# First tiles in new orders, and attention weights that multiply x1 before Wv does

## The edit

Two things are changed. First, attention: V is not computed any more. `gather` multiplies x1 (frames by channels, kept in three buffers) with the turned probabilities, a copy brings the product out of PSUM (`take_att`), and `attend` multiplies it with the centred Wv. The sums of the probabilities come from the Exps themselves (`accum_out`), and bv is added to h by GpSimd (`add_bias`). In the steps `down(d, 2)` now stands between `gather` and `attend`. Second, the orders of the first tiles: step 3 is written out too; turn_probs(1) and gather(1) go before up(0, 0); blur 4 goes into step 3; the Exps start batch by batch; a Gelu of one column is put ahead of gelu(0, 0). Some semaphore thresholds follow from the new orders and are left out here.

```diff
+            def add_bias(n):
+                pool.wait_ge(rows_in, 16)
+                pool.wait_ge(xh1_ready, n + 1)
+                nc.gpsimd.tensor_tensor(batches(h_all, n), batches(h_all, n), bv_sb.unsqueeze(1).to_broadcast([P, J, C]),
+                                        ALU.add).then_inc(biased, 1)
...
             def exps(t):
-                act.wait_ge(least_ready, t + 1)
                 if t >= 1:
                     act.wait_ge(probs_turned, t)
-                for j in TURN:
+                for n, j in enumerate(TURN):
+                    act.wait_ge(least_ready, J * t + n + 1)
                     nc.scalar.activation(probs[:, j], masked[:, j], ACT.Exp, bias=least[t % 2][:, j:j + 1],
-                                         scale=-1.0).then_inc(probs_ready, 1)
+                                         scale=-1.0, accum_out=sums[t % 2][:, j:j + 1]).then_inc(probs_ready, 1)
...
-            def take_v(p):
-                act.wait_ge(v_done, p + 1)
-                if p >= 2:
-                    act.wait_ge(attn_done, p - 1)
-                nc.scalar.activation(v_sb[p % 2][:, :, 0:C].rearrange("p (s i) c -> p i s c", s=2),
-                                     scores[:, 1, 2 * T:4 * T].rearrange("p (i s c) -> p i s c", i=2, s=2),
-                                     ACT.Copy).then_inc(v_ready, 1)
+            def take_att(t):
+                act.wait_ge(gathered, t + 1)
+                nc.scalar.activation(att_sb[:], mixed[:, 2 * T:4 * T], ACT.Copy).then_inc(att_ready, 1)
...
             take_u(0)
             take_w1(0)
-            take_w1(1)
             exps(0)
             take_probs(0)
             take_x1(1)
+            take_att(0)
+            take_w1(1)
             take_u(1)
-            take_v(1)
             exps(1)
+            take_probs(1)
             take_x2(0)
-            take_probs(1)
+            take_att(1)
+            nc.scalar.activation(gelu_warm[:], minus_half[:, 0:1], ACT.Gelu)
             gelu(0, 0)
             gelu(0, 1)
-            share_gap(0)
-            take_x1(2)
             gelu(0, 2)
             gelu(0, 3)
-            take_u(2)
+            take_x1(2)
             gelu(0, 4)
             gelu(0, 5)
+            take_u(2)
+            take_x2(1)
+            share_gap(0)
             gelu(0, 6)
             gelu(0, 7)
-            for k in range(3, TILES):
+            exps(2)
+            take_x1(3)
+            take_probs(2)
+            gelu(1, 0)
+            gelu(1, 1)
+            share_gap(1)
+            take_u(3)
+            for e in range(2, E):
+                gelu(1, e)
+            for k in range(4, TILES):
                 step(k)
...
+            def take_att(t):
+                dve.wait_ge(gathered, t + 1)
+                if t >= 1:
+                    dve.wait_ge(attn_done, t)
+                V.tensor_copy(att_sb[:], mixed[:, 2 * T:4 * T]).then_inc(att_ready, 1)
             def smallest(p):
                 dve.wait_ge(scores_done, p + 1)
...
+                for j in TURN:
+                    V.tensor_tensor_reduce(out=masked[:, j], in0=scores[:, j // 2, (j % 2) * T:(j % 2 + 1) * T], in1=mask[:],
+                                           scale=1.0, scalar=BEYOND, op0=ALU.add, op1=ALU.min,
+                                           accum_out=least[p % 2][:, j:j + 1]).then_inc(least_ready, 1)
+            def residual(t):
+                dve.wait_ge(probs_ready, J * (t + 1))
+                V.reciprocal(rsum[:], sums[t % 2][:]).then_inc(rsum_ready, 1)
+                dve.wait_ge(rsum_ready, t + 1)
+                dve.wait_ge(biased, t + 1)
+                dve.wait_ge(attn_done, t + 1)
                 for j in range(J):
-                    last = V.tensor_tensor_reduce(out=masked[:, j], in0=scores[:, j // 2, (j % 2) * T:(j % 2 + 1) * T], in1=mask[:],
-                                                  scale=1.0, scalar=BEYOND, op0=ALU.add, op1=ALU.min,
-                                                  accum_out=least[p % 2][:, j:j + 1])
-                last.then_inc(least_ready, 1)
-            def residual(t):
-                dve.wait_ge(attn_done, t + 1)
-                V.reciprocal(rsum[:], mixed[:].rearrange("p (j c) -> p j c", j=J)[:, :, C]).then_inc(rsum_ready, 1)
-                dve.wait_ge(rsum_ready, t + 1)
-                for j in range(J):
-                    last = V.scalar_tensor_tensor(out=h2_all[:, J * t + j], in0=mixed[:, j * T:j * T + C],
+                    last = V.scalar_tensor_tensor(out=h2_all[:, J * t + j], in0=mixed[:, j % 2 * T + j // 2 * C:j % 2 * T + (j // 2 + 1) * C],
                                                   scalar=rsum[:, j:j + 1], in1=h_all[:, J * t + j],
                                                   op0=ALU.mult, op1=ALU.add)
                 last.then_inc(h2_ready, 1)
...
                 choose(r)
-                if d > 0:
-                    combine(d, 0)
-                take_v(p)
+                combine(d, 0)
                 if live(o):
                     finish(o)
+                take_att(t)
                 residual(t)
                 weigh(r)
                 moments_2(t)
-                if d == 0:
-                    combine(d, 0)
                 combine(d, 1)
                 take_w(r)
                 scale_2(t)
...
-            take_v(0)
             pool_pairs(2)
             smallest(0)
+            take_w1_rest(0)
             take_even(2)
             pool_pairs(3)
-            take_w1_rest(0)
             residual(0)
             moments_2(0)
-            pool_z(2)
             smallest(1)
             scale_2(0)
             take_w1_rest(1)
-            pool_pairs(4)
+            pool_z(2)
             moments_1(2)
             variance_1(2)
-            take_even(3)
             dve.wait_ge(b1_part_ready, 1)
             V.tensor_reduce(b1_sum[:], b1_part[:], AX.X, ALU.add).then_inc(b1_sum_ready, 1)
             dve.wait_ge(b1_sum_ready, 1)
             V.tensor_tensor(b1_f[:], b1_sum[:], w1_cols_sb[:, E * C:E * C + E], ALU.add).then_inc(b1_ready, 1)
+            residual(1)
+            moments_2(1)
+            take_even(3)
+            pool_z(3)
+            scale_2(1)
+            moments_1(3)
+            variance_1(3)
             rank(0)
             choose(0)
-            residual(1)
-            moments_2(1)
-            pool_z(3)
             weigh(0)
-            scale_2(1)
+            pool_pairs(4)
             take_w(0)
-            take_v(2)
-            moments_1(3)
-            variance_1(3)
+            smallest(2)
+            rank(1)
             take_even(4)
-            smallest(2)
             pool_z(4)
-            for k in range(3, TILES):
+            choose(1)
+            moments_1(4)
+            variance_1(4)
+            take_att(2)
+            residual(2)
+            weigh(1)
+            moments_2(2)
+            combine(0, 0)
+            combine(0, 1)
+            take_w(1)
+            scale_2(2)
+            combine(0, 2)
+            combine(0, 3)
+            smallest(3)
+            for k in range(4, TILES):
                 step(k)
             rank(LAST - 1)
             choose(LAST - 1)
             combine(LAST - 2, 0)
+            take_att(LAST)
             residual(LAST)
             weigh(LAST - 1)
...
+            def centre_w1(half):
+                pe.wait_ge(w1_in, 16)
+                pe.wait_ge(h_ready, 1)
+                rows_of = slice(half * C, (half + 1) * C)
+                MM(hidden[half][:], centre_g[rows_of], w1_sb[rows_of], start=True, stop=True).then_inc(w1_centred, 1)
...
                 MM(scores[:, 0, 0:2 * T], wuv[:, 0], x1t[:], start=True, stop=True).then_inc(u_done, 1)
-                for i in range(2):
-                    last = MM(scores[:, 1, (2 + i) * T:(3 + i) * T], x1t[:, i * T:(i + 1) * T], wuv[:, 1], start=True, stop=True)
-                last.then_inc(v_done, 1)
             def score(p):
                 pe.wait_ge(u_ready, p + 1)
-                pe.wait_ge(v_ready, p + 1)
...
-            def attend(t):
+            def gather(t):
                 pe.wait_ge(probs_t_ready, t + 1)
-                pe.wait_ge(v_ready, t + 1)
                 if t == 0:
                     pe.wait_ge(wr_ready, 1)
                     pe.wait_ge(bias_ready, 1)
+                elif t == 1:
+                    pe.wait_ge(h2_ready, 1)
                 else:
                     pe.wait_ge(lg_ready, t)
-                for j in range(J):
-                    last = MM(mixed[:, j * T:j * T + C + 1], probs_t[:, j], v_sb[t % 2][:, j], start=True, stop=True)
+                for i in range(2):
+                    for s in range(2):
+                        last = MM(mixed[s * C:(s + 1) * C, (2 + i) * T:(3 + i) * T], xh1[t % 3][:, i, s], probs_t[:, 2 * s + i],
+                                  start=True, stop=True)
+                last.then_inc(gathered, 1)
+            def attend(t):
+                pe.wait_ge(att_ready, t + 1)
+                for i in range(2):
```

(147 more changed lines are left out.)

## The program it belongs to

```python
def tok(x, blur_kernel):
    x = _max_pool_same(x, 2, 1)
    x = depthwise_conv_3_taps(x, blur_kernel)
    return _max_pool_same(x, 2, 2)

def attn(x, Wq, bq, Wk, bk, Wv, bv):
    Q, K, V = x @ Wq + bq, x @ Wk + bk, x @ Wv + bv
    attn = jnp.einsum('bqd,bkd->bqk', Q, K) / jnp.sqrt(jnp.float32(dk))
    attn = causal * attn + (1.0 - causal) * -NEG_INF
    probs = jax.nn.softmax(attn, axis=2)
    return jnp.einsum('bqk,bkd->bqd', probs, V)

def ffn(x, gamma, beta, Wr, br, W1, b1, W2, b2):
    xn = (x - mu) * jax.lax.rsqrt(var + EPS) * gamma + beta
    logits = jnp.einsum('bsd,de->bse', xn, Wr) + br
    top_vals, top_idx = jax.lax.top_k(logits, 2)
    w_full = softmax(top_vals) at top_idx, zero elsewhere
    for e in range(8):
        h = jax.nn.gelu(xn @ W1[e] + b1[e], approximate=False)
        y = y + (h @ W2[e] + b2[e]) * w_full[..., e, None]
    return y

h = tok(x, blur_kernel)
h = h + attn(layernorm(h), ...)
h = h + ffn(layernorm(h), ...)
```

## Baseline

| | |
|---|---|
| time, median of 3 (lowest, highest) | 139.11 us (139.06, 139.40) |
| the profiled execution's own time | 139.29 us |
| its span | 137.5 us |
| TensorE matmul busy | 127.6 us (93%) |
| VectorE busy | 106.4 us (77%) |
| ScalarE busy | 86.4 us (63%) |
| GpSimd busy | 56.6 us (41%) |
| granted TensorE clock, mean | 0.996 |

### Its profile

The page is one execution under the profiler, slowest core; times in us unless marked ns, Lnnn a source line. Parts: engine busy times, 40 slices in busy tenths (PEclk is TensorE's granted clock), DMA queues, the critical chain, the costliest instruction groups (busy, mean ns, idle before and its releaser), DMA issues.

```text
span 137.5 us, 2550 instructions
## 1 busy us (share of the span) xinstructions
PE 127.6 (93%) x664; PEld 75.6 (55%) x664; DVE 106.4 (77%) x534; ACT 86.4 (63%) x157; POOL 56.6 (41%) x64
## 2 busy tenths in 40 slices
PE   6997999668799999999999999999999899979992
PEld 2474555246467554774486559545754555433462
DVE  3279888999968789598889979994987678674581
ACT  4012462539569775987898599779977895816300
POOL 3002632050263339522980595256027305443770
PEclk9999999999999999999999999999999999999998
DMA  3999600000038003810571094118204900865702
GB/s 72 331 207 396 247 5 0 0 5 0 0 114 198 2 10 114 191 38 5 156 159 38 5 217 88 41 35 232 48 1 118 226 6 12 200 148 161 182 5 76
DMA packets 9166, 14.05 MB, mean 102 GB/s; under 512 B 960, under 2 KB 3520, under 8 KB 9152
## 3 DMA queue, kind: packets, MB, share of 16 engines
q1 hardware_dynamic: 8432, 13.12, 35.5%
q10 hardware_dynamic: 720, 0.77, 2.3%
HBM read 12.70 MB, written 1.18 MB: 101 GB/s over the span
## 4 chain that ended last, share of the span: by engine, by line
PE 68%; issue 3%; DVE 3%; POOL 1%; ACT 1%; DVEq 0%; POOLq 0%
PE expert L916 20%; PE hidden L902 12%; PE hidden L903 9%; PE mixed L975 4%; PE scores L955 3%; PE mixed L987 3%; PE turned L928 2%; PE turned L963 2%; PE scores L943 2%; PE scores L945 2%; PE turned L1010 1%; PE scores L916 1%; PE mixed L1010 1%; PE turned L999 1%; PE scores L936 1%
## 5 line engine op out<-in xcount | busy, mean ns | idle before, releaser
L481 ACT ACTIVATE g_sb<-hidden,b_f 128x512 f32<-128x512 f32 x64 | 40.6, 685 | 19.1 <-PE hidden L903 19.0
L916 PE MATMUL expert<-g_sb,w_b 128*64 128x512 f32 x120 | 30.4, 610 | 0.5 <-DVE yw L704 0.5
L902 PE MATMUL hidden<-x2t,w_hi 128*128 128x512 f32 x64 | 29.0, 454 | 0.6 <-ACT g_sb L481 0.4
L903 PE MATMUL hidden<-x2t,w_lo 128*128 128x512 f32 x64 | 25.2, 394 | 0.0
L704 DVE SCALAR_TENSOR_TENSOR yw<-expert,w_b,w_bc 128x512 f32<-128x512 f32 x30 | 22.0, 747 | 3.8 <-PE expert L916 3.5
L357 POOL TENSOR_TENSOR rstd<-ve,minus_half 128x4 f32<-128x4 f32 x8 | 8.1, 1010 | 33.4 <-DVE ve L643 33.4
L902 PEld LDWEIGHTS hidden<-x2t,w_hi 128*128 128x128 f32 x64 | 12.1, 189 | 14.9 <-issue 13.7
L375 POOL TENSOR_TENSOR y<-yw 128x512 f32<-128x512 f32 x8 | 10.3, 1287 | 10.2 <-DVE split L654 8.3
L337 POOL TENSOR_TENSOR rstd<-ve,minus_half 128x4 f32<-128x4 f32 x8 | 8.1, 1014 | 11.2 <-DVE ve L602 11.2
L903 PEld LDWEIGHTS hidden<-x2t,w_lo 128*128 128x128 f32 x64 | 12.1, 190 | 0.8
L916 PEld LDWEIGHTS expert<-g_sb,w_b 128*64 128x64 f32 x120 | 6.8, 135 | 10.3 <-issue 7.1
(11 more groups left out here) (143 smaller groups left out, 222.3 us busy)
## 6 DMA issues: line engine op xcount, KB each, us to landing
w_bc<-w_dram SPq DMA_DIRECT2D x30, 256.0 KB, 4.7
x_sb<-in_x SPq DMA_DIRECT2D x3, 768.0 KB, 7.7
out<-h_all SPq DMA_DIRECT2D x7, 128.0 KB, 1.9
x_sb<-in_x SPq DMA_DIRECT2D x2, 384.0 KB, 5.0
w_bc<-w_dram ACTq DMA_DIRECT2D x2, 256.0 KB, 5.1
w_cols_sb<-in_w_cols SPq DMA_DIRECT2D x1, 260.0 KB, 9.8
w_b<-in_w SPq DMA_DIRECT2D x1, 258.0 KB, 9.5
w_sb<-in_w SPq DMA_DIRECT2D x1, 256.0 KB, 6.2
```

The costliest lines, as they stand in the source:

```text
L481: nc.scalar.activation(g_sb[r % 2][e][:], hidden[e % 2][:], ACT.Gelu, bias=b1_f[:, e:e + 1]).then_inc(g_ready, 1)
L902: MM(hidden[e % 2][:], w1_hi[:, e], x2t[r % 2][:], start=True, stop=False)
L903: MM(hidden[e % 2][:], w1_lo[:, e], x2t[r % 2][:], start=False, stop=True).then_inc(hidden_done, 1)
L916: last = MM(pair_bank(d, q)[half * C:(half + 1) * C], w2_sb[:, 2 * q + half], g_sb[d % 2][2 * q + half][:], start=True, stop=True)
```

## Measured

The kernel now needs 4.4% more time.

The changed kernel took 145.73 us (median of 6, 145.02 to 148.27) against 139.15 us before; the ratio is 1.0441, with a 95% interval of 1.0397 to 1.0485. It is 4.4% slower, where 135.3 us had been forecast.

The account below looks back on a forecast made before the run. The prediction took TensorE to set the pace from about 40 us on, with waits for VectorE or ScalarE before. 139.1 - 2.4 (matmuls) - 1.4 (order of the first tiles) = 135.3 us, range 133.4 to 137.4.

Parts of the forecast that it names:

- TensorE sets the pace from 40 us on: Steady tiles: a tile takes 12.84 us from one L975 to the next, and TensorE hardly waits.
- 0.94 us of products in place of 1.28 us: Attention matmuls, each tile: V projection (0.44) and probabilities-V products (0.84) go; new ones cost 0.94; 2.7 us for eight, 2.4 counted.
- The copy between the products is hidden by one expert pair: Between the two new attention products: one expert pair (1.01 us) covers the copy, if VectorE comes to it in time.
- strongest way to the other side: Steady tiles: residual 1.1 us later, weights or split tile late, TensorE waits 0.8 us in five tiles; 140.7 us; slower 0.06.
- The new orders are worth 1.4 us: First tiles: reordered work fills the 1.1 and 1.3 us waits and part of the 0.7; 1.4 of 3.1 us counted.
- four waits of TensorE in the start: Before about 40 us: TensorE waits four times for VectorE or ScalarE, those for VectorE being 1.3, 1.1 and 0.7 us.

## Afterwards

### Why the prediction was wrong

The prediction was 135.3 us and the kernel took 145.7 us (145.02 to 146.17 us at full clock). Its steps one by one:

- **TensorE sets the pace from 40 us on, so each product taken off it is time: this step failed.** TensorE was 93% busy and waited for almost nothing, but the two products that compute V did not set the tile's time. Beside them lay a path just as long: TensorE's transposes of the probabilities (from 70.20 us), ScalarE's copy of the result (70.83 to 71.43 us), and TensorE's next transposes (71.57 us). The V products (71.12 to 71.57 us) ran beside that copy. With the V products of five tiles left out of the kernel before, 2.2 us of matmul time, it took 139.50 against 139.62 us, a tile stayed at 12.84 us, and TensorE waited 0.28 us for the copy. The profile's chain of waits in the kernel before had run through those products, so their place in that chain did not show that removing them pays.
- **0.94 us of products in place of 1.28 us, 0.34 us a tile, 2.4 us credited: the sizes were right, the credit was not.** The two new groups took 0.49 and 0.47 us. The old product of probabilities and V took 0.93 us in the timeline (72.04 to 72.97 us), so the new groups only replaced it; the V products removed beside it were free.
- **The copy between the products is hidden by one expert pair: true for TensorE in the steady tiles, not for VectorE.** The pair hides the copy and puts the second product off, so the residual begins 6.07 us into the tile in place of 4.81 us. VectorE's program is in a fixed order, so the combination behind the residual ends 1.2 us later, and TensorE waits 0.59 us for the bank which that combination frees. With that combination and the next moved one place earlier on VectorE, the wait was gone and the time fell from 146.1 to 143.3 us, a tile from 13.70 to 13.13 us. The prediction had the late residual (some 1.1 us; it was 1.26) as its strongest way to the other side, but named the weights or the split tile as what would come late, and its 140.7 us for that case still kept the 2.4 us of credit.
- **The sums of the Exps were not counted at all: a cost left out.** In the kernel before, sums that nothing reads made it 1.5% slower (141.72 against 139.53 us), 0.34 us a tile. In the changed kernel, leaving the sums out gave back about 1.3 us, 0.15 us a tile. The prediction has no term for ScalarE's work.
- **The new orders are worth 1.4 us: left open.** The prediction counted four waits of TensorE in the start, three of them for VectorE; the trace has five of 0.4 us or more between 8 and 62 us, four of them for VectorE (the one left out, 0.6 us for the normalised x1, stayed). The three that it named went, others of 1.15, 0.84, 0.78 and 0.68 us came, and the start, up to the logits of tile 2, became 1.7 us longer. With the attention part alone and the old orders the kernel took 147.0 us against 146.1 us with both, with intervals that overlap, so the orders are not what made it slow, and neither nothing nor 1.4 us is excluded. In single profiles the logits of tile 3 begin at 68.49 us in the kernel before, at 73.06 us with the attention part alone and at 71.03 us with both: the start was made longer by the attention part, and the orders took some of it back (a part of the 2.0 us is a granted clock of 0.84 from 20 to 30 us in the profile with the old orders). The new orders without the attention part were not run. That it is the added copy which makes the start longer is argued from the wait for it of 1.15 us (1.8 us in the old orders), and not shown by a run that removes it.

**The main cause.** The attention part of the change makes a steady tile 0.86 us longer, 13.70 against 12.84 us, and the V products that it takes away were worth nothing (0.1 us for five tiles, inside the uncertainty). The larger piece is the expert pair between the two attention products, which delays VectorE's residual and the combination behind it: moving the combinations gave back 0.57 us a tile and 2.8 us in all. The smaller piece is the accumulator reads of the Exps: leaving them out of the changed kernel gave back 0.15 us a tile and about 1.3 us in all, and adding them to the kernel before cost 0.34 us a tile and 2.2 us in all. The two were not taken out together. Simply added, the two runs on the changed kernel make up 0.72 of the 0.86 us a tile and 4.1 of some 6.5 us; the rest, in the start and in the last tiles above all, was not isolated.

The Trainium skill, "Perfetto Trace Analysis", section Optimization Strategy, says to find the gaps on the engine in question and what semaphore ends each, and that the same gap repeating for a stretch can mean too few buffers. Here the gap that repeats is 0.57 to 0.59 us in each tile, ended by VectorE's combination. It was removed by an earlier place in VectorE's order, with no buffer more; whether one more bank would have removed it too, no run shows.

### What to carry to other kernels

Before crediting removed work on the busiest engine, look at what its next instruction would wait for: here another engine's result came 0.14 us ahead of it, and removing 0.44 us a tile brought nothing. That the profile's chain of waits runs through the work does not settle it. When a new hop goes into a chain, and filler work is put over it, check the engine whose fixed order has the late instruction ahead of other work, and move the independent work in front of it. A seemingly free extra output may be an extra instruction: count it on the engine that gives it, by its place in the loop and not by its share of the span.

### What the runs showed of the hardware

- An Exp with a sum is followed by a separate read of the accumulator. A 128x128 Exp takes 390 ns with and without it, but four in a row take 1.19 us up to the next instruction without sums (68.89 to 70.08 in the kernel before) and 1.55 us with them (70.17 to 71.72), about 0.09 us more for each. The Trainium skill, "ScalarE: Activation LUTs", section What ACT_TABLE_LOAD costs, states that activations back to back overlap by about 93 ns; the spacing of 0.30 us without sums agrees, and with sums that gain is lost.
- In the changed kernel a copy on ScalarE began at 69.52 us and took 0.60 us, the table load at 70.14 us took 1.28 us, and the first Exp began at 71.43 us: the change of table cost 1.3 us in all. The Trainium skill, "ScalarE: Activation LUTs", section What ACT_TABLE_LOAD costs, puts a change of table at about 2.66 us, drain included; its 1283 ns for the load agrees, no drain shows here, and the measurement decides.
- The granted clock was 0.71 from 10 to 20 us in one profile of the changed kernel, so part of that stretch was at the lower of the two levels (1.2 of 2.4 GHz), and it was 1.00 there in the second one. In both TensorE had been busy about the same in the 10 us before (8.07 and 8.11 us). Nothing in these rows tells the two apart beforehand.
